# Perceiver attention: projections paired on every second head, values split from their staging tiles

## The diff under test

The plan takes keys and values of the next unit together at heads 1 and 5, and the queries of the next unit together with an output of the unit before at heads 3 and 7; even heads have no projection. VectorE leaves the values in their two staging tiles, and a new entry "y", at head 0 of the unit that uses them, splits them from there: ScalarE the high part, GpSimd the low part. The three copies that fill up the stacked operands of the scores now follow the queries, and the splits of the weights move with the projections.

```diff
 def l1_plan():
-    plan = [("q", 0, 0), ("k", 0, 0), ("v", 0, 0), ("v", 0, 1), ("q", 0, 1), ("s", 0, 0), ("s", 0, 1), ("k", 0, 1)]
+    plan = [("k", 0, 0), ("q", 0, 0), ("v", 0, 0), ("y", 0, 0), ("v", 0, 1), ("y", 0, 1), ("k", 0, 1), ("s", 0, 0),
+            ("s", 0, 1), ("q", 0, 1)]
     for u in range(UNITS):
+        ahead = u < UNITS - 1
...
-            if u:
-                plan += {0: [("v", u, 0), ("v", u, 1)], 1: [("x", u - 1, 1)], 4: [("o", u - 1, 0)],
-                         5: [("o", u - 1, 1)]}.get(h, [])
-            if h == 6:
+            if u and not h:
+                plan += [("y", u, 0), ("y", u, 1), ("x", u - 1, 1)]
+            if ahead and h in (1, 5):
+                plan += [("k", u + 1, h // 4), ("v", u + 1, h // 4)]
+            if ahead and h in (3, 7):
+                plan += [("q", u + 1, h // 4)]
+            if u and h in (3, 7):
+                plan += [("o", u - 1, h // 4)]
+            if h == 7:
                 plan.append(("x", u, 0))
-            if u < UNITS - 1 and h in (2, 3, 6, 7):
-                plan.append(("qk"[h in (3, 7)], u + 1, h // 4))
...
# GpSimd
-                    if kind == "k":
+                    if kind == "q":
                         pool.wait_ge(hi_done, s.job((kind, u, i)) + 1)
...
-                    if kind == "v":
...
+                    if kind == "y":
+                        pool.wait_ge(vh_done, s.h * 2 * UNITS + 2 * u + i + 1)
+                        g.tensor_tensor(v_part(i, True), v_raw(i), f32(v_part(i, False)), ALU.subtract).then_inc(vl_done, 1)
...
# ScalarE
                     if kind == "x":
                         act.wait_ge(ring_free, s.job(("c", u, 4 * i + 3)) + 5)
+                        if u and i == 0:
+                            act.wait_ge(ring_full, s.job(("o", u - 1, 1)) + 1)
...
-                    if kind == "v":
...
+                    if kind == "y":
+                        if u:
+                            act.wait_ge(ring_full, s.job(("c", u - 1, G1 - 1)) + 1)
+                        act.wait_ge(ring_free, s.job(("v", u, i)) + 5)
+                        a_.activation(v_part(i, False), v_raw(i), ACT.Copy).then_inc(vh_done, 1)
...
# VectorE
                     if kind == "v":
-                        stage_v(s, None, e, s.n + u // HB)
+                        dve.wait_ge(ring_full, s.job(e) + 1)
+                        if u == 0:
+                            dve.wait_ge(tmp_done, s.stage0() + 2)
+                        else:
+                            dve.wait_ge(vl_done, s.h * 2 * UNITS + 2 * (u - 1) + i + 1)
+                        dve.wait_ge(w_lo[WV], s.n + u // HB + 1)
+                        v_.tensor_tensor(tmpv[:, i, :, :], bank2(s, e),
+                                         vrow[:, :].unsqueeze(1).broadcast_to([P, 2, FEAT]), ALU.add).then_inc(ring_free, 1)
...
# TensorE
                     if kind == "s":
                         if i % 4 == 0:
-                            pe.wait_ge(ring_free, s.job(("k", u, i // 4)) + 5)
+                            pe.wait_ge(ring_free, s.job(("q", u, i // 4)) + 5)
                             pe.wait_ge(stack_done, 48 * (s.h * 2 * UNITS + 2 * u + i // 4 + 1))
...
                     if kind == "c":
                         if i == 0:
-                            pe.wait_ge(tmp_done, s.stage(("v", u, 1)) + 3)
+                            pe.wait_ge(vl_done, s.h * 2 * UNITS + 2 * u + 2)
```

More of the change, by code:

```diff
@@ L100 @@
 L1_PLAN = l1_plan()
-L1_JOBS = [e for e in L1_PLAN if e[0] not in "sx"]
+L1_JOBS = [e for e in L1_PLAN if e[0] not in "sxy"]
 L1_QK = [e for e in L1_PLAN if e[0] in "qk"]
@@ L115, in staged @@
     def staged(self):
-        return [e for e in self.order if e[0] in "VLv"]
+        return [e for e in self.order if e[0] in "VL"]
     def gelus(self):
@@ L156, in outputs_after @@
         n = 0
-        while at + n < len(self.order) and self.order[at + n][0] in "OGo":
+        while at + n < len(self.order) and self.order[at + n][0] in "OGov":
             n += 1
@@ L324, in build @@
         g_done = sem("g_done")
+        vh_done, vl_done = sem("vh_done"), sem("vl_done")
         ch_done, cl_done = sem("ch_done"), sem("cl_done")
@@ L332, in build, with v_part, v_raw @@
         block = stack.enter_context(nc.Block())
+        def v_part(i, lo):
+            tiles = lv[:, 2 * i:2 * i + 2, 0:G1 * 64].rearrange("p t (e n) -> p t e n", n=64)
+            return tiles[:, :, :, 32:64] if lo else tiles[:, :, :, 0:32]
+        def v_raw(i):
+            return tmpv[:, i, :, :].rearrange("p t (e n) -> p t e n", n=32)
         def alone(eng):
@@ L626, in l1 @@
                                        ).then_inc(stack_done, 16)
-                    if kind == "v":
-                        vh = lv[:, 2 * i:2 * i + 2, 0:G1 * 64].rearrange("p t (e n) -> p t e n", n=64)
-                        tmp_lo(s.job((kind, u, i)), vh[:, :, :, 0:32], vh[:, :, :, 32:64],
-                               tmpv[:, s.slot((kind, u, i)), :, :].rearrange("p t (e n) -> p t e n", n=32))
+                    if kind == "y":
+                        pool.wait_ge(vh_done, s.h * 2 * UNITS + 2 * u + i + 1)
+                        g.tensor_tensor(v_part(i, True), v_raw(i), f32(v_part(i, False)), ALU.subtract).then_inc(vl_done, 1)
                     if kind == "x":
@@ L635, in l1 @@
                         n = s.n + u // HB
-                        if u % HB == 2 and i >= 6:
-                            w_lo_part(WQ, n + 1, i - 6, 2)
+                        if u % HB == 2 and i == 5:
+                            w_lo_part(WK, n + 1, 0, 2)
+                            w_lo_part(WK, n + 1, 1, 2)
+                        if u % HB == 2 and i in (6, 7):
+                            w_lo_part(WV, n + 1, i - 6, 2)
                         if u % HB == 3 and i in (0, 1):
-                            w_lo_part(WK, n + 1, i, 2)
-                        if u % HB == 3 and i in (3, 4):
-                            w_lo_part(WV, n + 1, i - 3, 2)
+                            w_lo_part(WQ, n + 1, i, 2)
                         if (u, i) in ((0, 1), (0, 2)):
                             w_lo_part(WO, n, i - 1, 2)
-                        if (u, i) in ((HB, 5), (HB, 6)):
-                            w_lo_part(WO, n, i - 5, 2)
+                        if (u, i) == (HB, 7):
+                            w_lo_part(WO, n, 0, 2)
+                        if (u, i) == (HB + 1, 0):
+                            w_lo_part(WO, n, 1, 2)
                     if (kind, u, i) == ("c", UNITS - 1, 3):
@@ L882, in l1 @@
                         ins.then_inc(hi_done, 1 + s.outputs_after(e))
-                    if kind == "v":
-                        vh = lv[:, 2 * i:2 * i + 2, 0:G1 * 64].rearrange("p t (e n) -> p t e n", n=64)
-                        hi_of_tmp(s, None, e, vh[:, :, :, 0:32],
-                                  tmpv[:, s.slot(e), :, :].rearrange("p t (e n) -> p t e n", n=32))
+                    if kind == "y":
[3 more added lines that the diff above has]
+                        a_.activation(v_part(i, False), v_raw(i), ACT.Copy).then_inc(vh_done, 1)
                     if kind == "t":
@@ L897, in l1 @@
                             split_hi(WO, n)
-                        if (u, i) == (HB, 5):
+                        if (u, i) == (HB, 7):
                             act.wait_ge(ring_free, s.job(("o", HB - 1, 1)) + 5)
                             split_hi(WO, n)
+                        if u % HB == 2 and i == 5:
+                            split_hi(WK, n + 1)
                         if u % HB == 2 and i == 6:
-                            split_hi(WQ, n + 1)
[L903 to L908, removed]
+                            act.wait_ge(ring_free, s.job(("v", u + 1, 1)) + 5)
+                            split_hi(WV, n + 1)
+                        if u % HB == 2 and i == 7:
+                            act.wait_ge(ring_free, s.job(("q", u + 1, 1)) + 5)
+                            copy_pa(n + 1)
+                            split_hi(WQ, n + 1)
                     if kind == "L":
@@ L1252, in l1 @@
                             recip_of(0)
-                    if kind in "sx":
+                    if kind in "sxy":
                         continue
@@ L1297, in l1 @@
                             dve.wait_ge(ph_ld, 32 * (s.h * PHASES + 4 + 1))
+                            dve.wait_ge(vl_done, (s.h + 1) * 2 * UNITS)
                         stage_ln_tile(s, e)
@@ L1566, in l1 @@
                             pe.wait_ge(w_lo["qk".index(kind)], n + 1)
-                        if kind == "q" and u in (0, 2) and i == 0:
+                        if kind == "k" and u in (0, 2) and i == 0:
                             pe.wait_ge(ring_free, s.src.job(("X", u // 2, 3)) + 5)
```

## What the kernel has to compute

```python
# x = ctx_2048, latents = result of the first layers; b = 8, p = 256, k_len = 256, NH = 16, DH = 32
h = jnp.concatenate([x, latents], axis=1)
q = (latents @ q_w + q_b).reshape(b, k_len, NH, DH)
kv = (h @ kv_w + kv_b).reshape(b, p + k_len, NH, DH, 2)
kmat, v = (kv[..., 0], kv[..., 1])
attn = jnp.einsum('bkhd,bnhd->bhkn', q, kmat) / DH
attn = jnp.where(full_mask[:, None, None, :], attn, -jnp.inf)
attn = softmax(attn)
attn_out = jnp.einsum('bhkn,bnhd->bkhd', attn, v).reshape(b, k_len, H)
attn_out = attn_out @ out_w + out_b + residual
```

## Baseline

| | us |
|---|---|
| median of 3 runs (3494.49 to 3494.88) | 3494.61 |
| profiled execution, own time | 3496.54 |
| its span | 3494.7 |
| busy in the span: PE / DVE / ACT / POOL | 3303.2 / 2065.7 / 1705.9 / 1389.3 |
| busy from 1320 to 1360 us, inside the first Perceiver attention: PE / DVE / ACT / POOL | 35.28 / 34.38 / 32.29 / 17.91 |
| PE waiting for normalised probabilities (POOL L490), 1250 to 1540 us | 1.5 |
| PE busy with one head's scores / transposes / context | 0.63 / 1.09 / 1.20 |
| PE busy with one query projection | 1.43 |

### Profiler output for the unedited kernel

One profiled execution on the slowest core, in us unless ns is written; L12 is line 12 of the kernel. 1 busy time (PEld: TensorE's weight loads), 2 busy tenths in 40 slices (PEclk: granted clock), 3 DMA queues, 4 the chain that ended last, 5 costly groups with the idle time before them and its releaser, 6 DMA issues.

```text
span 3494.7 us, 55546 instructions
## 1 busy us (share of the span) xinstructions
PE 3303.2 (95%) x19648; PEld 2882.8 (82%) x19648; DVE 2065.7 (59%) x3568; ACT 1705.9 (49%) x3681; POOL 1389.3 (40%) x1495
## 2 busy tenths in 40 slices
PE   7999999999999988889999999999999999888899
PEld 6888888888878877777878888888888787777777
DVE  5555566555563388884265555665555624888832
ACT  3444444444443388773344444444444434787632
POOL 5333344333342255453153434444343423554521
PEclk9999999999999999999999999999999999999999
DMA  3111111111111211112221101111110122111111
GB/s 108 50 33 48 33 48 31 43 39 34 47 34 58 78 30 41 25 34 85 78 77 33 49 27 45 36 37 48 33 48 28 40 63 70 28 41 25 45 59 39
DMA packets 66910, 161.70 MB, mean 46 GB/s; under 512 B 22417, under 2 KB 22545, under 8 KB 65745
## 3 DMA queue, kind: packets, MB, share of 16 engines
q1 hardware_dynamic: 59136, 135.77, 12.7%
q0 software_dynamic: 7632, 24.06, 2.8%
HBM read 138.68 MB, written 8.39 MB: 42 GB/s over the span
## 4 chain that ended last, share of the span: by engine, by line
PE 78%; DVE 12%; ACT 5%; POOL 2%; issue 2%; DMA 0%; ACTq 0%; SPq 0%; DVEq 0%; POOLq 0%
PE ring L1338 68%; PE ring L1358 5%; PE scores L1338 4%; DVE arena L1262 4%; ACT probs L705 2%; DVE nms L973 2%; DVE nm L971 2%; PE ring L1606 1%; ACT arena L879 1%; POOL hT_lo L474 1%; DVE arena L938 1%; POOL probs L490 1%; DVE res L967 1%; DVE tmp L962 1%; DVE tmp L951 0%
## 5 line engine op out<-in xcount | busy, mean ns | idle before, releaser
L1338 PE MATMUL ring<-w_hi,arena 128*128 128x512 f32 x2176 | 737.9, 398 | 33.0 <-DVE arena L1262 19.8
L457 POOL TENSOR_TENSOR w_lo<-w_raw,w_hi 128x1024 fp32r<-128x1024 f32 (+1 forms) x224 | 507.2, 2269 | 356.0 <-ACT w_hi L683 355.7
L474 POOL TENSOR_TENSOR arena<-tmp,arena 128x512 fp32r<-128x512 f32 x160 | 209.8, 1311 | 898.5 <-ACT arena L700 898.5
L490 POOL TENSOR_SCALAR probs<-probs,rc 128x256 f32<-128x256 f32 (+1 forms) x768 | 412.3, 552 | 364.2 <-DVE rc L977 363.7
L705 ACT ACTIVATE probs<-scores,nms 128x257 f32<-128x257 f32 (+1 forms) x768 | 411.5, 541 | 255.5 <-DVE nms L973 250.1
L1338 PEld LDWEIGHTS ring<-w_hi,arena 128*128 128x128 f32 x2176 | 412.3, 189 | 124.1 <-issue 28.1
L1338 PE MATMUL ring<-hT_hi,w_hi 128*128 128x512 f32 (+1 forms) x1280 | 473.8, 370 | 7.0 <-POOL hT_lo L474 3.4
L1338 PE MATMUL ring<-hT_hi,w_lo 128*128 128x512 f32 (+1 forms) x1280 | 471.9, 369 | 0.0
L1338 PE MATMUL ring<-hT_lo,w_hi 128*128 128x512 f32 (+1 forms) x1280 | 471.7, 369 | 0.0
L1338 PE MATMUL ring<-w_lo,arena 128*128 128x512 f32 x1088 | 430.1, 395 | 0.0
L967 DVE TENSOR_TENSOR res<-ring,res 128x512 f32<-128x512 f32 x416 | 285.2, 686 | 226.4 <-PE ring L1338 219.0
(11 more groups left out here) (97 smaller groups left out, 6407.5 us busy)
## 6 DMA issues: line engine op xcount, KB each, us to landing
w_raw<-wsets SPq DMA_DIRECT2D x208, 512.0 KB, 3.6
vr_raw<-vrows SPq DMA_DIRECT2D x52, 256.0 KB, 3.8
arena<-arena POOLq DMA_DIRECT2D x32, 256.0 KB, 3.1
res<-x SPq DMA_DIRECT2D x16, 256.0 KB, 3.6
latents<-res POOLq DMA_DIRECT2D x4, 1024.0 KB, 4.8
arena<-arena POOLq DMA_DIRECT2D x32, 128.0 KB, 2.2
res<-latents POOLq DMA_DIRECT2D x4, 1024.0 KB, 6.1
out<-res SPq DMA_DIRECT2D x16, 256.0 KB, 2.0
```

Source lines behind the costliest of these rows:

```text
L457: ins = g.tensor_tensor(W[1][:, lo:lo + width], w_raw[:, lo:lo + width], f32(W[0][:, lo:lo + width]), ALU.subtract)
L474: g.tensor_tensor(dst_lo, src, f32(dst_hi), ALU.subtract).then_inc(tmp_done, 1)
L490: ins = g.tensor_scalar(dst[:, q, :], dst[:, q, :], rc[:, j, q:q + 1], 1.0, ALU.mult, ALU.mult)
L1338: ins = t_.matmul(dst, lhs[a], rhs[b], start=(k == 0), stop=(k == n - 1))
```

## Forecast, written ahead of the run

With no engine full, chains between engines set the pace; 8 - 1.2 + 1 - 3.5 gave some 4 us a unit at most, taken as 1.2 us over 14 units, plus 17 us: 3512 us, range 3468 to 3546.

## Timing with the edit

Run time went up by 3.2%.

The changed kernel takes 3605.81 us (median of 4 runs, 3599.55 to 3608.59) against 3494.74 us beside it: ratio 1.0315, 95% interval 1.0297 to 1.0332, so 111 us slower. The profiled execution has a span of 3601.9 us, and its mean granted clock of TensorE is 0.969 where before had 0.991.

A forecast was written before the change was run, and what follows sets the result against it.

The forecast's parts named there:

- A projection no longer waits for the bank of the one before: Perceiver attention stages: removing TensorE's waits for a bank VectorE still splits returns most of 24.7 us, about 3.5 us a unit.
- The two waits that it started from: TensorE's waits in the Perceiver stages, 24.7 us for key or query banks, 10.2 us for split values; some 6 us a unit.
- Each pairing of projections leaves a hole: TensorE idles some 1.8 us behind keys and 2.2 us behind queries, twice each a unit: plus 8 us.
- The 1.2 us taken off for what this chain cost before: Chain from projection to transposes two heads later: its exposed part already costs some 1.2 us, subtracted from the 8 us.
- The chain of some 6.4 us behind queries: Behind queries, an output (1.40 us) and an even head face a chain of some 6.4 us, leaving some 2.2 us hole.
- The late split of the values: Split behind the previous unit's last context, while TensorE has 1.4 us of work: plus 1 us on a 1.45 us wait.
- VectorE's idle share swallows part of it, so I take 1.2 us.: Cuts the summed cost of some 4 us a unit at most to 1.2 us over 14 units, plus 17 us.
- The full sum: Per unit in the Perceiver stages: 8 - 1.2 + 1 - 3.5 = some 4 us at most.
- The strongest way that the prediction named to the other side: Ready work refills even heads, holes close, bank waits stay removed: 2 us less in each of 14 units, 3467 us; faster 0.32.

## Review

### Why the prediction was wrong

It forecast slower, which is right, but 3512 us with a range to 3546 us; 3605.81 us were measured. A unit below is one batch element with its 8 heads, and 14 of the 16 units make the projections of a next one. The main cause of the outcome: at four odd heads of each such unit TensorE comes to the transposes before the probabilities are ready and stands still for about 1.9 us (a hole), and after a part of these pauses its clock falls to half. Filling the holes with useless products, which leaves the chain as it is, took 62 us of the 111 us back (3544.14 us, clock of the stage from 0.89 to 1.00); taking the odd head's exponent, reciprocal and normalisation ahead of the split of the projection (ScalarE's and VectorE's work that empties its bank), with the plan left as changed, took 81 us back (3524.85 us).

- A projection no longer waits for the bank of the one before, which was to return some 3.5 us a unit. Right: TensorE waited 51.3 us for VectorE's split of keys and queries before and nothing after, which is 3.7 us in each of the 14 units. The two waits that it started from, 24.7 and 10.2 us in 290 us, are some 5 us a unit and not 6; its sum does not use the 6.
- Each pairing of projections leaves a hole: some 1.8 us behind keys, some 2.2 us behind queries, because the next odd head's softmax is queued behind the split. Right: the trace has 1.89 us and 1.95 us. The waits for probabilities rose from 26.7 to 118.1 us, 6.5 us a unit, against 8 - 1.2 = 6.8 us in the sum. The 1.2 us taken off for what this chain cost before has no row: before, these waits came to 1.5 us from 1250 to 1540 us, 0.2 us a unit. The chain of some 6.4 us behind queries has no row either, and an even head comes to 2.92 us by its busy times (scores 0.63, transposes 1.09, context 1.20), not 2.8.
- The late split of the values costs 1 us more a unit. Too high: its wait went from 20.3 to 27.1 us, 0.5 us a unit. With the values alone put back to head 0 the kernel took 3622.09 us, so they are not what makes it slow.
- "VectorE's idle share swallows part of it, so I take 1.2 us." This step failed. The full sum was some 4 us a unit, 56 us over 14 units, which is some 3551 us; at full clock, with the holes filled, the kernel took 3544.14 us, 49 us more than the 3494.74 us of before, 3.5 us a unit. The holes stand in the trace at about their full length, so VectorE's idle time elsewhere did not shorten them; the discount had no row behind it.
- The clock of TensorE was left out of the sum. This is the larger miss, 62 us. The trace of before had it at 0.99 in this stage with pauses of up to 1.7 us for banks, and the prediction took every product at its duration of before. After a 1.89 us hole the granted clock was 0.50 from 1318.3 to 1321.5 us, and eight transposes took 1.92 instead of 1.09 us; over the span the same 19648 products kept TensorE busy for 63.7 us longer.

In stretches of half a microsecond the clock stood below full for 102.4 us in all from 1200 to 1650 us of the changed kernel, for 20.5 us from 1200 to 1600 us of the kernel before, again for 20.5 us from 1200 to 1620 us with the holes filled, and for 54.6 us from 1200 to 1620 us with the odd head's exponent ahead of the split.

The Trainium skill says, in "TensorE: Matmul & The Clock Gate", section "Part 1: The HAM clock gate", that the array's clock has two levels, 1.2 and 2.4 GHz, set by how busy the array has been; its section "A second HAM failure mode: psum-queue depth-cycling" tells of a kernel in which frequent short pauses between groups of products made it swing between the two. The trace agrees: 0.50 and 1.00, with a pause of 1.89 us ahead of the fall that is shown.

The strongest way that the prediction named to the other side, that ready work refills the even heads, did not come, as the waits for probabilities show: an even head has scores, transposes and a context alone, and the jobs behind stand in TensorE's order behind the odd head's transposes.

### What to carry to other kernels

When a reordering puts TensorE's work into bursts, count the work between a burst and the first job that needs a result queued behind the burst's evacuation on the other engines; where it was shorter than that chain (here 7.5 us from the start of the evacuation to the transposes), a hole came each time, and idle time of the other engines elsewhere did not shorten it. Price a hole twice: its length, and the products after it at the slower clock (here 62 us beside 47 to 49 us). If TensorE is to work in bursts, try ScalarE, VectorE and GpSimd with the next softmax ahead of the burst's evacuation: here that took 81 of the 111 us back, though not all.

### What the runs showed of the hardware that was not expected

A pause of 1.89 us after 8 us of unbroken work was followed by 3.2 us at half clock. Not every such pause was: before the transposes at 1305.76 us TensorE had waited 1.95 us, and the clock stayed at 1.00 from 1306 to 1318 us. From 1290 to 1560 us TensorE waited 21 times for probabilities, 1.88 to 1.97 us each: after 8 of the 11 waits behind keys the eight transposes took 1.53 to 1.92 us, after the other 3 and after all 10 behind queries 1.09 us. In the first stage seven waits for the split values, of 1.36 to 2.60 us, were each followed by a context of 2.07 to 2.08 us, where the kernel before had contexts of 1.21 us behind waits of 1.45 us. Two pauses in a row, the transposes behind queries and then the context that waits for the values:

```profile
1329.88 1.09 PE L1385 MATMUL ring<-ident,probs 128*128 128x128 f32 x8 [1.95 <-POOL probs L503]
...
1332.34 2.08 PE L1633 MATMUL ring<-arena 128*128 128x256 f32 x8 [1.36 <-POOL arena L642]
```

So the length of a pause alone did not decide whether the clock fell; what did is left open here. In the kernel before, waits of up to 1.7 us left the stage at 0.99. And work that nobody needs made the kernel 62 us faster: seven products of 512 columns in a hole took 1.76 us, and with the holes so filled the clock of the stage was 1.00.
